# One scaled pick against copy and multiply: where the relation mask is applied in a graph network's second layer

**Trace summary.** The page is one execution under the profiler, slowest core; times in us unless marked ns, Lnnn a source line. Parts: engine busy times, 40 slices in busy tenths (PEclk is TensorE's granted clock), DMA queues, the critical chain, the costliest instruction groups (busy, mean ns, idle before and its releaser), DMA issues.

```text
span 2865.6 us, 68312 instructions
## 1 busy us (share of the span) xinstructions
PE 2278.8 (80%) x18737; PEld 1572.1 (55%) x18738; DVE 1852.4 (65%) x6335; ACT 977.6 (34%) x2660; POOL 1637.7 (57%) x1717
## 2 busy tenths in 40 slices
PE   2888899866676666666699999798888888888887
PEld 2433479655564444444699999544444444444443
DVE  7999975356756666666766666655555555555555
ACT  2655770125533333333000000244444444444442
POOL 6245777636667777776000000277777777777773
PEclk9999998859966665565799999699999999999997
DMA  1000000122223333332000000233333333333322
GB/s 38 1 1 10 1 3 3 44 60 62 67 61 73 70 70 73 70 70 60 13 2 3 2 2 2 36 53 53 51 52 52 52 52 51 52 52 52 51 53 31
DMA packets 249340, 115.06 MB, mean 40 GB/s; under 512 B 154019, under 2 KB 248059, under 8 KB 249184
## 3 DMA queue, kind: packets, MB, share of 16 engines
q1 hardware_dynamic: 198768, 79.14, 11.6%
q0 software_dynamic: 50416, 33.72, 8.6%
HBM read 104.79 MB, written 7.92 MB: 39 GB/s over the span
## 4 chain that ended last, share of the span: by engine, by line
POOL 24%; PE 21%; issue 19%; DMA 3%; DVE 2%; ACT 1%; POOLq 0%; DVEq 0%; ACTq 0%
POOL adj L723 17%; PE psum L875 12%; POOL scr L697 7%; DMA scr<-msg_table,scr 2%; PE psum L870 2%; PE psum L940 1%; DMA adj<-node_table,adj 1%; PE psum L955 1%; PE psum L1059 1%; PE psum L1069 1%; PE psum L1075 1%; PE psum L1053 1%; PE psum L1062 1%; PE psum L948 1%; PE psum L1037 1%
## 5 line engine op out<-in xcount | busy, mean ns | idle before, releaser
L723 POOL DMA_INDIRECT adj<-node_table,adj x784 | 753.1, 961 | 722.7 <-issue 702.0
L697 POOL DMA_INDIRECT scr<-msg_table,scr x560 | 537.6, 960 | 224.7 <-issue 157.4
L875 PE MATMUL psum<-scr,adj 128*128 128x144 bf16 x6600 | 414.5, 226 | 0.0
L875 PEld LDWEIGHTS psum<-scr,adj 128*128 128x128 f16 x6600 | 412.9, 98 | 0.0
L1218 ACT ACTIVATE scr<-psum,side 128x48 f32<-128x48 f32 x1120 | 233.4, 317 | 142.5 <-PE psum L955 103.4
L1883 DVE CAST adj<-psum 128x192 bf16<-128x192 f32 x196 | 70.1, 358 | 314.1 <-PE psum L1075 312.2
L940 PE MATMUL psum<-scr 128*48 128x64 f32 x1120 | 127.4, 282 | 165.3 <-DMA scr<-msg_table,scr 88.9
L1453 DVE TENSOR_SCALAR scr<-iota_all,scr 128x250 f16<-128x250 f16 (+1 forms) x784 | 240.6, 371 | 0.2 <-DVE scr L1423 0.2
L1166 ACT ACTIVATE adj<-psum 128x250 f32 (+1 forms) x392 | 181.5, 487 | 132.7 <-PE psum L820 128.4
L813 PE MATMUL psum<-scr 128*128 128x250 f16 (+1 forms) x784 | 188.3, 326 | 45.4 <-DVE scr L1456 20.9
L1053 PE MATMUL psum<-ident,adj 128*64 128x128 f32 x784 | 118.6, 274 | 131.2 <-issue 65.8
(11 more groups left out here) (363 smaller groups left out, 3817.3 us busy)
## 6 DMA issues: line engine op xcount, KB each, us to landing
scr<-msg_table SPq DMA_DIRECT2D x280, 93.8 KB
adj<-rel_rows SPq DMA_DIRECT2D x196, 128.0 KB
adj<-node_table,adj POOLq DMA_INDIRECT x784
scr<-msg_table,scr POOLq DMA_INDIRECT x560
scr<-src_rows SPq DMA_DIRECT2D x70, 128.0 KB
adj<-in_edge_attr_dram SPq DMA_DIRECT2D x390, 16.0 KB
msg_table<-scr SPq DMA_DIRECT2D x25, 192.0 KB, 1.9
rec_table<-rel_b,idx_msg POOLq DMA_INDIRECT x140
```

What stands on the lines that cost most here:

```text
L697: pool.indirect_dma_start(out=GM[:, k, t * D:(t + 1) * D], out_offset=None, in_=msg_table, in_offset=bass.IndirectOffsetOnAxis(ap=IDX[:, k ...
L723: pool.indirect_dma_start(out=G3[:, k, t, 0:D], out_offset=None, in_=node_table, in_offset=bass.IndirectOffsetOnAxis(ap=IDX3[:, k, t:t + 1 ...
L875: last = nc.tensor.matmul(psum[:, 3 + (b - 1) % 5, (m - m0) * PART:(m - m0 + 1) * PART], lhsT=adj_blk[:, q, m, :], rhs=parts[:, q, :, :], ...
```

**Old kernel.**

| | us |
|---|---|
| median of 3 runs | 2867.99 (2864.45 to 2873.6) |
| the profiled execution | 2867.34, span 2865.6 |
| TensorE matmul busy | 2278.8 (80% of the span) |
| VectorE busy | 1852.4 (65%) |
| GpSimd busy | 1637.7 (57%) |
| ScalarE busy | 977.6 (34%) |

**Reference program.**

```python
def _L1_gnn_ref(inputs, norm, weight1, weight2, bias1, bias2, src, dst, rel_type):
    h1 = jax.nn.relu(jnp.einsum('ni,rij->nrj', inputs, weight1) + bias1)
    h2 = jnp.einsum('nrj,rjo->nro', h1, weight2)
    msg = h2[src, rel_type] * norm
    agg = jax.ops.segment_sum(msg, dst, num_segments=inputs.shape[0])
    return jax.nn.relu(agg + bias2)

h = jnp.maximum(_layernorm(x, axis=-1), 0.0)
x = x + _L1_gnn_ref(h, edge_weight1, L1_gnn_weight1, L1_gnn_weight2, L1_gnn_bias1,
                    L1_gnn_bias2, src, dst, edge_type_8)
```

**Modification.** ScalarE copies the 192 columns with one unscaled activation. VectorE then multiplies them in place by the mask, waits for its own multiply on a new semaphore, and sums as before. The wait for the mask moves from ScalarE to VectorE.

```diff
             def pick(u, t, s, n, e):
                 act.wait_ge(s_gg, e + 5)
-                act.wait_ge(s_gmask, n + 1)
                 act.wait_ge(s_gw, e + 1)
-                for r in range(RG):
-                    last = nc.scalar.activation(TMP1[:, u, r * D:(r + 1) * D], psum[:, 6 + u, r * D:(r + 1) * D], ACT.Copy, scale=MG[:, s, t, r:r + 1])
-                last.then_inc(s_gtmp, 1)
+                nc.scalar.activation(TMP1[:, u, :], psum[:, 6 + u, 0:RG * D], ACT.Copy).then_inc(s_gtmp, 1)
...
-            def tile_message(v, u, c, e, begun):
+            def tile_message(v, u, s, t, c, n, e, begun):
                 dve.wait_ge(s_gtmp, e + 3)
                 if begun:
                     dve.wait_ge(s_gseg, e - 3)
+                dve.wait_ge(s_gmask, n + 1)
+                picked = TMP1[:, u, :].rearrange("p (r f) -> p r f", f=D)
+                vec.tensor_tensor(picked, picked, bc(MG[:, s, t, :], D), ALU.mult).then_inc(v_pick, 1)
+                dve.wait_ge(v_pick, e + 1)
                 vec.tensor_reduce(WG[:, 2 * v + u, :], TMP1[:, u, :].rearrange("p (r f) -> p f r", f=D), AX.X, ALU.add)
                 vec.tensor_scalar(OHD[:, 2 * v + u, :], iota_256[:, 0:P], rel_b[:, cut(c, 1)], None, ALU.is_equal).then_inc(s_gw, 1)
...
-                            tile_message((k + 1) % 2, u, c + (2 * k - 2 + u), e + (2 * k - 2 + u), ...)
+                            tile_message((k + 1) % 2, u, ((k - 1) % 4) // 2, 2 * ((k - 1) % 2) + u, c + (2 * k - 2 + u), n + ((k - 1) // 2), e + (2 * k - 2 + u), ...)
...
-                    tile_message(1, u, ST - 2 + u, e + (6 + u), True)
+                    tile_message(1, u, 1, 2 + u, ST - 2 + u, n + 1, e + (6 + u), True)
```

More of the change, by code:

```diff
@@ L211, in gnn @@
         v_mask = sem("v_mask")
+        v_pick = sem("v_pick")
         s_rowready = sem("s_rowready")
@@ L1701, in body1 @@
                         for u in range(2):
-                            tile_message((k + 1) % 2, u, c + (2 * k - 2 + u), e + (2 * k - 2 + u), not (first and k < 3 and isinstance(b, int)))
+                            tile_message((k + 1) % 2, u, ((k - 1) % 4) // 2, 2 * ((k - 1) % 2) + u, c + (2 * k - 2 + u), n + ((k - 1) // 2), e + (2 * k - 2 + u), not (first and k < 3 and isinstance(b, int)))
                         if extra:
@@ L1715, in finish1 @@
                 at = (lambda v: v) if isinstance(b, int) else dve.snap
-                g, e = at(b * 4), at(b * 8)
+                g, e, n = at(b * 4), at(b * 8), at(b * 2)
                 dve.load(ubase[0:1], base_all[0:1, 4 + ST + UG:5 + ST + UG])
```

**Effect.** Run time stayed within half a per cent, up by 0.28%.

The changed kernel takes 2873.47 us (median of 20 runs, 2868.69 to 2888.82) against 2865.94 us before (20 runs): 7.5 us more, a ratio of 1.0028 with a 95% interval of 1.0017 to 1.0039. The profiled execution of the change took 2871.05 us, in the lower half of its runs, 3.7 us more than the one of before.

The account below looks back on a forecast made before the run. GpSimd's gathers were taken to set the pace in the second layer's later part, with VectorE about drawing level. 12 us over 108 steps plus 8 us in the first 32 made 20 us, so 2888 us, 8 in 10 between 2860 and 2932.

Parts of the forecast that it names:

- gathers set the pace of the later part: Second layer, 1042 to 1342 us: GpSimd waits 67.4 us for its own issue, only 5.2 us for ScalarE.
- the length of a multiply: VectorE's added multiply of 192 columns: 0.35 us, estimated from 64 columns at 213 ns and 128 at 280 ns.
- The direction: Whole kernel: slower, by 20 us; chance 0.63 for slower by over 0.3%.
- the term for the first 32 steps: Steps beside the transposes: VectorE's extra work, partly given back by shorter picks, costs 0.25 us per step, 8 us.
- the looped term: 108 later steps: two multiplies and their waits, 0.94 us against 0.83 us of slack; 0.11 us per step, 12 us.
- The sum's wait for its multiply: VectorE, each step: 0.12 us for each of two waits, taken from the mask's second multiply (3.7 us over 30).
- the way to the other side: 640 to 1000 us: shorter picks give back half of GpSimd's 37.6 us wait, 2849 us; chance 0.11 for over 0.3% faster.

**Why the change cost 7.5 us where 20 us were forecast.**

**The main cause of the loss is collisions between VectorE's new multiply and GpSimd's gathers.** GpSimd's indirect gathers set the pace of the layer's 108 looped steps. A multiply with both inputs in SBUF that is running when a gather starts holds it by up to 0.27 us. In the looped steps the gathers' own time grew from 415.1 to 424.8 us, and these steps from 556.8 to 566.6 us. With the multiply's 192 columns read from PSUM instead of SBUF in those steps, at the same 348 ns each, their time went back to 555.9 us and the kernel's to 2861.29 us, 0.18% below before, where the change is 0.28% above it.

**In the first 32 steps ScalarE pays back more than VectorE's work costs there.** With the unscaled copy alone and no multiply, the kernel was 16 us faster than before; with the multiply alone and the scaled picks kept, 18 us slower, and 10.6 us of that lie in the first 32 steps, where the gathers hardly grew and VectorE's work itself is on the path. By stretch (first to 129th gather, then to the end of the last; from one trace each):

| kernel | first 32 steps, us | looped steps, us | median against before, us |
|---|---|---|---|
| before | 181.3 | 556.8 | |
| ScalarE's copy alone | 163.6 (-17.7) | 555.2 (-1.6) | -16.3 |
| VectorE's multiply alone | 191.9 (+10.6) | 566.1 (+9.3) | +17.9 |
| the change, two traces | 174.2 and 177.2 (-7.1 and -4.1) | 566.6 and 568.0 (+9.8 and +11.2) | +7.5 and +8.7 |

By stretch the two halves add up to about the change: in the first 32 steps -17.7 + 10.6 = -7.1 us, in the looped steps -1.6 + 9.3 = 7.7 us. By the medians they add up to 1.6 us where the change measured 7.5, and the two traces of the change show 2.7 and 7.1 us more in the layer; with intervals of 3 to 4 us on each median the difference is not clear of noise, and what makes it up is not shown.

**Point by point.** That gathers set the pace of the later part was right, and so was the length of a multiply, forecast from two smaller ones as 0.35 us and measured as 0.348. The direction was right; 20 us forecast against 7.5 measured is out by more than a factor of two. The step that failed is the term for the first 32 steps, 8 us lost where the traces show 7.1 and 4.1 us gained: the forecast put ScalarE's relief too low. That the looped term came out near is luck.

- *Looped steps: VectorE's 0.94 us per step against 0.83 us of slack, 12 us lost.* The time lost there is 10 to 11 us, but not by this. The sum's wait for its multiply was 4.0 us over 118 between 1042 and 1342 us, 0.03 us each and not 0.12, and VectorE's wait for TensorE fell from 0.83 us to 0.16 us per step (9.5 us over 58) without reaching zero. The kernel whose multiply reads PSUM, with 2.7 us of such waits left in the same 300 us, lost nothing. The step left out was that VectorE can slow GpSimd without any semaphore between them. The trace of before had the signs: 25 gathers over 1.0 us, 21 of them with one of VectorE's compares, which read one tensor, running 0.13 us after their start.
- *First 32 steps: VectorE's work in the loop costs 8 us net.* This term had the wrong sign. VectorE's work does cost 10.6 us there, but the picks give back 17.7 us. The forecast took ScalarE for an engine that does not set the pace, which holds in the later part only. Beside the transposes ScalarE copies the gather's indices in the same queue as the picks, and a pick took 0.88 us in four activations where one of 0.33 us does. With the short picks alone GpSimd's wait for this copy fell from 37.6 to 19.2 us between 640 and 1000 us. The forecast had this as the way to the other side, half of the 37.6 us back, and that is about what the short picks gave; it should have been in the sum.

What stays open is why the multiplies pile up at the starts of gathers (57 of 280 start between 0.075 us before and 0.025 us after one; spread evenly over the 1.32 us between gathers, 21 would). It seems to come with the holding, which no run shows by itself: of the 216 multiplies that read PSUM 10 start there, where 16 would if spread evenly. A multiply moved to another place in VectorE's order was not tried.

**What to carry to other kernels.**

Where GpSimd's gathers set the pace, ask of each instruction added to VectorE not only whether it fits into the slack but whether it can hold a gather: here a multiply with both inputs in SBUF cost 10 us with slack to spare, and the same multiply with one input in PSUM cost nothing. Split a stage where its limits change before calling an engine off the path: ScalarE's time was worth 17.7 us in the first 32 steps and 1.6 us in the other 108. And in a queue that carries both work and a refill signal, a shorter instruction is worth what it takes off the signal's delay, whatever the engine's busy share.

**What the hardware showed that was not expected.**

- A gather is open to the collision only near its start. Multiplies that began 0.15 to 0.20 us after it left it at 0.95 us, and the multiplies themselves never grew (340 to 357 ns over all 280). Of the 111 one-hots OHD that ran during a held gather (over 1.0 us) 82 took over 0.4 us, mostly 0.44, where 0.28 is usual; of the 153 that ran during an ordinary one 15 did.
- Two inputs in SBUF are not the only way to hold a gather. VectorE's compare of 128x512 (L1643), which reads one tensor from SBUF, did so in the kernel whose multiply reads PSUM: all 13 gathers that started 0.15 to 0.35 us into it took over 1.0 us. One of them (start us, duration us):

```profile
923.50 0.49 DVE L1643 TENSOR_SCALAR scr<-scr,iota_p 128x512 f32<-128x512 bf16 x1
923.68 1.14 POOL L698 DMA_INDIRECT scr<-msg_table,scr  x1 [0.30 <-issue]
```

- One ScalarE copy of 192 columns out of PSUM takes 331 ns, one of 48 columns with a scale 317 ns, so the four pieces, 0.88 us in a row, cost far more than one whole. Columns count too: in the trace of the change ScalarE's copies for the transposes take 0.27 us for 128 columns and 1.02 us for 1024. What the scale alone costs no run shows.
- Reading 192 columns from PSUM rather than SBUF did not lengthen VectorE's multiply: 348 ns either way.
